# Softmax denominator of the expert weights: four halving additions on GpSimd in place of one reduction on VectorE

## The edit

The sum of the 16 exponentials of each of the 8 heads is computed by four additions on GpSimd (64, 32, 16 and 8 results per partition), each waiting for the one before. They stand behind the residual and ahead of the weighing in GpSimd's list. VectorE's reduction is gone; its reciprocal stands in the third ranking group of a step, no longer in the second.

```diff
+        z8 = sb("z8", [P, HEADS, 8])
+        z4 = sb("z4", [P, HEADS, 4])
+        z2 = sb("z2", [P, HEADS, 2])
...
+            def sum_top(t):
+
+                at_least(pool, zrec_ready, t)
+                wait_apart(pool, e16_ready, t + 1, apart_pool)
+                pool.tensor_tensor(z8[:], e16[:, :, 0:8], e16[:, :, 8:16], ALU.add).then_inc(z_step, 1)
+                wait_apart(pool, z_step, 4 * t + 1, apart_pool)
+                pool.tensor_tensor(z4[:], z8[:, :, 0:4], z8[:, :, 4:8], ALU.add).then_inc(z_step, 1)
+                wait_apart(pool, z_step, 4 * t + 2, apart_pool)
+                pool.tensor_tensor(z2[:], z4[:, :, 0:2], z4[:, :, 2:4], ALU.add).then_inc(z_step, 1)
+                wait_apart(pool, z_step, 4 * t + 3, apart_pool)
+                pool.tensor_tensor(zsum[:].rearrange("p (h o) -> p h o", o=1), z2[:, :, 0:1], z2[:, :, 1:2],
+                                   ALU.add).then_inc(z_step, 1)
...
                 if live(2):
                     residual(i + 2, b)
+                if live(-1):
+                    sum_top(i - 1)
                 if live(-1) and live(0):
                     weigh(i - 1)
...
             def exp_top(t):
                 act.wait_ge(drop_ready, t + 1)
-                at_least(act, z_step, t)
+                at_least(act, z_step, 4 * t)
...
-            def sum_top(t):
-
-                dve.wait_ge(e16_ready, t + 1)
-                dve.tensor_reduce(zsum[:], e16[:], AX.X, ALU.add).then_inc(z_step, 1)
-
             def one_over_sum(t):
                 at_least(dve, pool_step, 5 * t - 3)
-                dve.wait_ge(z_step, t + 1)
+                dve.wait_ge(z_step, 4 * t + 4)
                 dve.reciprocal(zrec[:], zsum[:]).then_inc(zrec_ready, 1)
...
                 if live(1):
                     rank(i + 1, 1 - b, b, 0, clear_other)
-                    if live(-1):
-                        rank(i + 1, 1 - b, b, 1, None, lambda: sum_top(i - 1), lambda: one_over_sum(i - 1))
-                    else:
-                        rank(i + 1, 1 - b, b, 1)
+                    rank(i + 1, 1 - b, b, 1)
                 elif live(-1):
-                    sum_top(i - 1)
                     one_over_sum(i - 1)
...
-                if live(1):
+                if live(1) and live(-1):
+                    rank(i + 1, 1 - b, b, 2, lambda: one_over_sum(i - 1))
+                elif live(1):
                     rank(i + 1, 1 - b, b, 2)
```

## What the kernel has to compute

```python
x = x + relu(concat(ln(x) @ W_self + b_self, mean_of_neighbours(ln(x)) @ W_nb + b_nb) @ W_comb + b_comb)
y = ln(x)
sim = einsum('pbnhd,hkpd->pbnhk', q(y), keys)            # 2 halves x 8 heads x 128 keys per row
sx, ix = top_k(sim[0], 16); sy, iy = top_k(sim[1], 16)
all_scores = sx[..., :, None] + sy[..., None, :]         # 256 per head
scores, pk_idx = top_k(all_scores, 16)
h = gelu(einsum('bnd,bnhkd->bnhk', y, down_embed[pk_idx]))
x = x + einsum('bnhk,bnhkd->bnd', softmax(scores) * h, up_embed[pk_idx])
```

## Baseline

| | |
|---|---|
| median of 3 runs | 486.99 us (486.95 to 487.14) |
| the profiled execution | 487.83 us, its span 486.1 us |
| VectorE (DVE) busy | 452.2 us, 93% |
| TensorE (PE) busy | 422.0 us, 87% |
| ScalarE (ACT) busy | 342.7 us, 70% |
| GpSimd (POOL) busy | 282.4 us, 58% |
| mean granted TensorE clock | 0.967 of full speed |

### One profiled run, no edit

The page is one execution under the profiler, slowest core; times in us unless marked ns, Lnnn a source line. Parts: engine busy times, 40 slices in busy tenths (PEclk is TensorE's granted clock), DMA queues, the critical chain, the costliest instruction groups (busy, mean ns, idle before and its releaser), DMA issues. The chain is left out here.

```text
span 486.1 us, 12034 instructions
## 1 busy us (share of the span) xinstructions
PE 422.0 (87%) x2640; PEld 281.3 (58%) x2640; DVE 452.2 (93%) x3171; ACT 342.7 (70%) x557; POOL 282.4 (58%) x592
## 2 busy tenths in 40 slices
PE   0669999899999999999999999999999999995612
PEld 0449667556665667566665676666656676562201
DVE  5846889999999999999999999999999999999983
ACT  1745676787788778877887778877887787744431
POOL 3831233567656665667566765676566756566452
PEclk9989999999999999999999999999999999998855
DMA  8967612443245423442254324541354231000001
GB/s 270 408 243 260 223 53 112 164 162 124 69 158 175 147 60 139 173 169 77 99 173 173 99 85 162 173 137 61 147 173 159 73 135 32 11 13 1 12 11 33
DMA packets 20297, 62.53 MB, mean 129 GB/s; under 512 B 2299, under 2 KB 16686, under 8 KB 16686
## 3 DMA queue, kind: packets, MB, share of 16 engines
q1 hardware_dynamic: 20270, 62.24, 37.0%
HBM read 55.42 MB, written 3.41 MB: 121 GB/s over the span
## 5 line engine op out<-in xcount | busy, mean ns | idle before, releaser
L952 PE MATMUL agg_ps<-hi,mask 128*128 128x257 f16 x676 | 153.6, 274 | 0.0
L951 PE MATMUL agg_ps<-lo,mask 128*128 128x256 f16 x650 | 146.3, 274 | 4.8 <-DVE lo L689 3.1
L554 ACT ACTIVATE sim_sb<-sim_ps,wsim_scale 128x512 f32<-128x512 f32 x104 | 71.2, 684 | 56.8 <-PE sim_ps L993 54.5
L768 DVE MATCH_REPLACE8 rest<-s,sim_sb 128x128 f32<-128x128 f32 x416 | 110.2, 278 | 0.0
L763 DVE MAX8 s<-sim_sb 128x8 f32<-128x128 f32 x416 | 89.7, 279 | 0.8 <-ACT sim_sb L554 0.7
L993 PE MATMUL sim_ps<-wsim_hi,x2t_hi 128*128 128x512 f16 x208 | 80.2, 385 | 11.3 <-POOL x2t_lo L424 10.0
L773 DVE MAX8 s<-rest 128x8 f32<-128x128 f32 x416 | 89.8, 280 | 0.0
L993 PE MATMUL sim_ps<-wsim_lo,x2t_hi 128*128 128x512 f16 x208 | 79.8, 384 | 0.0
L993 PE MATMUL sim_ps<-wsim_hi,x2t_lo 128*128 128x512 f16 x208 | 79.8, 384 | 0.0
L952 PEld LDWEIGHTS agg_ps<-hi,mask 128*128 128x128 f16 x676 | 68.0, 101 | 8.4 <-issue 0.4
L951 PEld LDWEIGHTS agg_ps<-lo,mask 128*128 128x128 f16 x650 | 63.8, 98 | 13.0 <-issue 5.7
(11 more groups left out here) (115 smaller groups left out, 766.7 us busy)
## 6 DMA issues: line engine op xcount, KB each, us to landing
raw<-in_adj_t SPq DMA_DIRECT2D x26, 1664.0 KB, 7.1
xs_cur<-xs SPq DMA_DIRECT2D x26, 128.0 KB, 6.8
x_cur<-in_x SPq DMA_DIRECT2D x25, 128.0 KB, 6.5
out_x<-out_sb SPq DMA_DIRECT2D x25, 128.0 KB, 5.8
xs<-in_x SPq DMA_DIRECT2D x3, 768.0 KB, 8.8
x<-in_wq_t SPq DMA_DIRECT2D x1, 2048.0 KB, 14.6
x<-in_keys_t SPq DMA_DIRECT2D x1, 1024.0 KB, 16.5
xs<-in_x SPq DMA_DIRECT2D x1, 896.0 KB, 7.1
```

The source lines that it names most:

```text
L554: act.activation(sim_sb[:, b, 4 * g:4 * g + 4], sim_ps[g % 2][:], ACT.Copy, scale=wsim_scale[:, 2:3]).then_inc(sim_ready, 1)
L768: done[k] = signal(dve.match_replace(rest[:, k], best[k][:, 0:8], sim_sb[:, b, q], TAKEN), sb_)
L951: pe.matmul(agg_ps[b][:, 0:D], mask[:, b, c], lo[:, c], start=False, stop=False)
L952: mm = pe.matmul(agg_ps[b][:, 0:D + 1], mask[:, b, c], hi[:, c, 0:D + 1], start=(c == 0), stop=(c == T - 1))
```

## On the chip

Slower: a run takes 4.1% more time than it did.

The changed kernel takes 507.49 us (506.2 to 507.81) against 487.06 us (486.95 to 487.24) for the kernel before, run beside it: a ratio of 1.0414, with a 95% interval of 1.0396 to 1.0432, so about 20 us slower. The profiled execution took 506.2 us, its span is 504.4 us, and the mean granted TensorE clock is 0.968 (0.967 before).

What follows compares the result with a forecast made beforehand. A ring through GpSimd's list, closing once per tile, was taken as the bound: additions of 1.6 us, partly swallowed by idle time, leave 0.9 us; 23 tiles give 21 us, taken as 18 us: 505 us, between 494 and 510.

Steps and rivals of the forecast that it cites:

- the ring: Chain from GpSimd's serial list through TensorE's products to the next tile's relu; claimed to close once per tile.
- The additions: Four additions on GpSimd between residual and weighing, behind the wait for the relu; estimated at 1.6 us with gaps.
- The idle time: GpSimd's 0.66 us idle ahead of the deviation; claimed to swallow part of the additions, leaving about 0.9 us.
- the reason for taking 3 us off: Claim that the ring gives a little back where ScalarE had other work queued: 18 us instead of 21 us.
- The wait that was to show it: TensorE's first similarity product waiting for GpSimd's low half, 0.36 us in 18 of 19 tiles; expected to grow.
- The later reciprocal: VectorE's reciprocal, moved to the third ranking group; claimed to come still before the normalisation needs it.
- VectorE's gain: Reduction off VectorE, 0.19 us per tile, claimed not on the ring; otherwise 482.2 us, with faster given 0.10.

## Review

### Why the prediction was right, and where it was off

The prediction was 505 us, slower by 18 us; the kernel takes 507.49 us, slower by 20 us.

**The main cause.** GpSimd works through a fixed list once per tile: it waits for ScalarE's relu, adds the residual, weighs the tile before, forms the deviation of the layer norm, normalises and sums the weights, and splits off the low half of the turned input. TensorE's similarity products wait for that half, and the products that the next relu needs stand behind them on TensorE's list. This ring sets the pace in the steady stretch. The four additions were put into it, behind the wait for the relu. They make the stretch from residual to deviation 3.28 us long instead of 2.38 us, and everything behind it on that list comes 0.90 us later after the residual. Between the first and the last residual, 24 tiles, the changed kernel takes 396.4 us instead of 378.8 us. With VectorE's work left as it was and the same four additions done once more at that place, the kernel took 506.46 us and that stretch 396.5 us; so the additions at this place are enough for it. It is not GpSimd as such: with the sum on GpSimd but ahead of the residual, in the wait for the relu, and the reciprocal where it had been, the kernel took 488.69 us, against 487.5 us for the kernel before.

**The additions were sized rightly as a sum.** The prediction put them at 1.6 us, took off 0.66 us that GpSimd had idled ahead of the deviation, and kept 0.9 us. In the trace the weighing starts 1.48 us behind the first addition (257.24 to 258.72 us). The idle time was a wait for VectorE's mean and variance; 0.58 us of it were used up, as the deviation still starts 1.12 us behind the start of a weighing of 1.03 us, and 0.90 us are left. Two small errors of the estimate cancelled. That the idle time swallows the first part was shown by itself: with only two additions more at that place the kernel took 489.86 us, 2.4 us slower, an eighth of what four cost.

**The step that failed: the reason for taking 3 us off.** The prediction counted 23 tiles of 0.9 us, 21 us, and went down to 18 us on the thought that ScalarE had other work queued, so that the ring would give a little back. The ring gained 17.6 us, but in the steady stretch almost nothing was given back: there 17 tiles take 15.85 us each before (residuals from 139.7 to 409.1 us) and 16.73 us after (139.5 to 423.9 us), 0.88 us more. The rest is missing at the two ends of the pipeline. Two of the 24 tiles do not meet the additions yet and take as long as before, and five, three at the start and two at the end, became only 0.40, 0.48, 0.64, 0.71 and 0.49 us longer. In all of these but the one of 0.71 us, VectorE's list and not the ring seems to have set the pace before: the deviation waited there 0.81 to 0.86 us for VectorE's mean and variance, against 0.66 to 0.68 us in most of the steady stretch, and with the sum made in the wait for the relu, the reciprocal in its old place and so a shorter list for VectorE, these four became 0.17 to 0.19 us shorter than before and the 17 steady ones 0.01 us. For the one of 0.71 us the cause stays open. That 18 us met 17.6 us is therefore luck in part.

**A term was left out: the end of the program.** From the last residual on, the changed kernel needs 48.0 us instead of 45.7 us. There the additions stand on the path to the last store: the chain that ended last runs through the four additions and the reciprocal of the last tile (493.8 to 495.6 us), and before it went from ScalarE's mark straight to the weighing. The additions make the longer end, not the reciprocal: with four extra additions behind the residual and VectorE's work as before the end took 47.9 us, with the later reciprocal alone 45.6 us. How the 2.3 us fall on the last tiles was not separated. These 2.3 us and the 17.6 us of the ring, less 1.6 us by which the first residual came earlier in that execution, make the 18.3 us between the two spans.

**The wait that was to show it was the wrong one.** The prediction read the ring off TensorE's wait of 0.36 us for the low half and expected TensorE to wait longer. That wait did not grow (6.5 us in 18 tiles before and after, between 100 and 400 us). The additions come ahead of the deviation, so they delay the normalised input and the low half alike; TensorE stands still at the first of them, the turn of the normalised input (on weight loads 6.7 us before, 21.9 us after), and comes to the second one just as late. That the ring closes through the low half is shown by one run with four extra additions behind the deviation, where of these two only the low half is late: it took 528.79 us, 42 us more than before (some 6 us of these from four tiles in which the granted clock was 0.50 for 3 to 4 us), and the wait for the low half rose to 1.9 us per tile while that for the normalised input stayed.

**The later reciprocal was free only in this company.** The prediction said that it would still come before the normalisation needs it. In the steady stretch of the changed kernel it does (in one tile the reciprocal ends at 260.78 us and the normalisation starts at 261.26 us), because the normalisation itself is late. Moved alone, with the sum left on VectorE, it made the normalisation idle 0.61 us per tile and the kernel take 498.29 us. So the change holds two costs, 0.9 and 0.6 us per tile, one behind the other on the same list; they overlap and do not add up, and to take away the larger one alone is not enough: with the additions ahead of the residual and the reciprocal still late the kernel took 501.52 us.

**VectorE's gain was rightly left out.** VectorE is busy for 298.97 of the 300 us between 100 and 400 us in the kernel before, which looks like the bound. With the sum made in the wait for the relu and the reciprocal in its old place, so with both costs removed and the reduction off VectorE, its 0.19 us per tile bought 1.0 us in 24 tiles and 0.01 us per tile in the steady stretch; VectorE was busy for 296.88 of the 300 us there. VectorE's list and the ring were almost equally long. The Trainium skill (GPSIMD Engine Reference, section Engine selection) sends a reduction along the free dimension, and additions on a tile, to VectorE; the runs agree here, since one reduction of 0.27 us became 1.5 us on GpSimd and gained nothing even at the best place tried.

**Contention was not it.** The Trainium skill (GPSIMD Engine Reference, section Specifications) says that GpSimd shares its interfaces to SBUF with VectorE and can contend with some of VectorE's instructions. In these traces neither slowed down: VectorE's replacements took 278 ns on average before and 276 ns after, its first maxima 279 and 278 ns, GpSimd's weighing 1037 and 1033 ns.

### What to carry to other kernels

When work moves to an engine that is idle for two fifths of the time, ask behind which wait it lands: ahead of the wait it cost next to nothing here (1.2 us in 488), behind the wait it delays all that follows on that list. Follow the list to the engine that comes back to it; if the ring closes once per tile, each microsecond counts once per tile, less the idle time that stands further down. Two delays on one list can hide each other, so a part of a change that seems free must be tried alone before it is called free.

### What was not expected of the hardware

Small additions on GpSimd hardly get cheaper with size: 64, 32, 16 and 8 results per partition took 0.32, 0.25, 0.21 and 0.20 us, and each dependent one started 0.18 us behind the end of the one before. So 120 additions per partition cost 1.5 us where VectorE's single reduction of 128 values took 0.27 us and delayed its successor by 0.19 us.
